# Sending tokens to expert slots earlier on GpSimd, and finding the owners of slots inside the experts' phase

## The chip, the cores and the metric

One core of one Trainium2 chip runs the whole program. The metric is the device time of one execution in microseconds (us). The time before is the median of three runs, 1738.12 us (1732.95 to 1739.13).

## The reference, cut to what matters

A residual stream `x` of 64 x 64 = 4096 tokens, 128 wide, in float32, goes through four layers. Each layer adds an attention-like update and then a mixture of 8 experts:

```
x = x + attention_k(layernorm(x), ctx)      # k = 0, 1, 3; k = 2 is a "depool" (normalise, project, mix)
x = x + experts_k(layernorm(x))             # softmax router, best expert (k = 0, 3) or best two (k = 1, 2)
```

Layer 1 also has a shared feed-forward of width 352 that every token passes: `y = sum_e w_e * expert_e(x) + shared(x)`. Nothing of this is altered by the change; only where and when some steps are issued.

## The kernel before, in words

The tokens are 32 tiles of 128 (`TILES`). The program has eight phases: attention 0 (`l0_attention`), experts 1, attention 2 (`l1_attention`), experts 3, depool 4, experts 5, attention 6 (`l3_attention`), experts 7. Each phase is one block: every engine has its own hand-written list of instructions with semaphore waits, and all engines meet at the end of the block. A row of the trace that names the line of a `Block()` (L1279, L1668, L590, L2485) as releaser is such a meeting.

**Routing.** During an attention phase the class `Dispatch` prepares the experts' phase. For each batch of two tiles GpSimd makes the normalised rows (`rstd_out`, L220 and L223; `rows_out`, L237), TensorE turns them and multiplies with the router (`turn` L258, `logits` L270), VectorE picks experts for a unit of tiles (`route`, L314 to L341), TensorE ranks tokens (`ranks`, L278 to L281), and VectorE turns ranks into rows of a DRAM table `slots` (`places`, L359 to L361, `dest`). The units are 8, 8, 8, 4 and 4 tiles, so unit 2 holds tiles 16 to 23, unit 3 tiles 24 to 27, unit 4 tiles 28 to 31. `scatter(pool, i)` (L247) then sends a tile's 128 rows to the table by an indirect DMA from GpSimd's queue: one DMA per tile with one expert per token, two with two experts (layers 1 and 2).

**Order on GpSimd.** `step_pool(j)` runs once per attention step j = 0 to 31: it sends up to `most` = 2 waiting tiles, and at even j it makes the rows of batch (j - 2) / 2, for which it waits for the updates of the first j tiles. A unit starts to be sent at step 13, 21, 29, 33 or 37 (`scatter_ready`). At steps 30 and 31 `most` is 0. `last_rows` makes the rows of batch 15, and `send_rest` sends all that is left, 14 tiles. In attention 0 and 6 this closes the attention phase. In attention 2 the object is handed to experts 3 (`behind`), and the 14 tiles, 28 DMAs, are sent at the start of that block. Attention 2's GpSimd also computes a reciprocal root for each tile's result, `y_rstd_out` (L1915, L1917), which VectorE's `update` (L1997 on) waits for.

**Owners.** When all tokens are counted, `owners` on VectorE (L368 to L387, 16 short dependent instructions) finds which expert owns each slot tile. It runs at the end of each attention phase, before the blocks meet. `first_slots` on SyncE waits for `owners` and for all sends to have landed (L397), then loads the first four slot tiles (L158), and goes on with the next.

**Experts 3** (`gated_experts_phase` with `L1_FFN`). TensorE runs the shared feed-forward of the first `front` = 4 of 8 groups of 512 tokens ahead of the slot tiles: for each group three units (`project_unit`, L687, two PSUM banks each out of four), ScalarE's Silu (L752), VectorE's product (`gate_unit`, L826), then the sum (`sum_shared`, L696), which VectorE adds to x (`add_shared`, L832). Then come 71 slot tiles (turn L656, project L668, sum L679), and last the shared groups that are left. VectorE copies each tile's expert weights (`weights`, L805); the first four copies stand before the first gate. In the last part VectorE also adds back the gathered answers of the first three groups (`update_x`, L843 to L850) that GpSimd gathers (L906). `update_x(g - front - 2)` comes after group g's gates, and what is left comes after the last `add_shared`.

Of the kernel before, what the change touches and what calls it, by code (L numbers as in the profile page):

```python
# [161 lines left out]
class Dispatch:  # L162
# [5 lines left out]
    def __init__(self, core, cfg, io, loaded, sb, m, units, turned_ps, small_ps):  # L168
# [35 lines left out]
        self.scattered = list(core.scattered_before)  # L204
        for b in range(self.batches):
            core.scattered_before[b % ROW_BUFS] += m * cfg.top * 16
        self.waiting = []

    def tokens_t(self, b):
        if self.cfg.shared:  # L210
# [153 lines left out]
    def owners(self, dve):  # L364

        core, cfg, V, link = self.core, self.cfg, self.core.nc.vector, self.step
        tiles = cfg.tiles
        link(V.tensor_tensor(self.shift[:, :], core.counts[:, :], self.io["regions"], ALU.add))  # L368
        link(V.tensor_scalar(self.rounded[:, :], core.counts[:, :], (P - 1) / 2, ROUND, ALU.add, ALU.add))
# [63 lines left out]
        for i in range(self.FIRST_LATE, self.LAST_WINDOW):  # L433
            self.window_pe(pe, i)

    def after_dve(self, dve):
        for i in range(self.FIRST_LATE, self.LAST_WINDOW):
            self.window_dve(dve, i)
            self.behind_window_dve(dve, i)
        self.owners(dve)  # L440

    def scatter_ready(self, j, most):
# [6 lines left out]

    def step_pool(self, pool, j, updated, most):  # L450

        for i in self.scatter_ready(j, most if j < TILES - 2 else 0):
            self.scatter(pool, i)
        if j % 2 == 0 and j >= 2:
            pool.wait_ge(updated[0], updated[1] + j)
            self.rstd_out(pool, (j - 2) // 2)
            self.rows_out(pool, (j - 2) // 2)
# [3 lines left out]
        self.rstd_out(pool, self.batches - 1)  # L461
        self.rows_out(pool, self.batches - 1)

    def send_rest(self, pool):

        for n in range(TILES, TILES + 10):
            for i in self.scatter_ready(n, TILES):
                self.scatter(pool, i)

    def ends_phase(self, on_pool=True):  # L470
        steps = self.step.value - self.at["route_step"]
# [83 lines left out]
def gated_experts_phase(core, cfg, io, loaded, behind=None):  # L555
# [34 lines left out]
    with ExitStack() as local:  # L590
# [191 lines left out]
        def _(dve):  # L782
# [75 lines left out]
            for s, v in loaded:  # L858
                dve.wait_ge(s, v)
            link = Link(dve, done["route_step"], at["route_step"])  # L860
            for r in range(HIDDEN):
                weights(r)
            for g in range(front):
                for c in range(units):
                    gate_unit(g, c)
                    if c == 1 and g > 0:
                        add_shared(g - 1)
            if front:
                add_shared(front - 1)
            for r in range(tiles):  # L870
# [19 lines left out]
        @block.gpsimd  # L890
        def _(pool):
            if behind is not None:
                behind.send_rest(pool)
            if not here:
                return
            pool.wait_ge(done["ways_back"], at["ways_back"] + 1)
            for b in range(2):
                pool.wait_ge(core.y_stored[b], (stored[b] + len(range(b, groups, 2))) * 16)
            for g in range(here):
                buf = g % GATHER_BUFS  # L900
                if g >= GATHER_BUFS:
                    pool.wait_ge(done["x_updated"], at["x_updated"] + g - GATHER_BUFS + 1)
                for t in range(GT):
                    for k in range(top):
                        i = g * GT + t
                        nc.gpsimd.indirect_dma_start(y_back(g, t, k), None, core.answers[0:tiles * P, :],  # L906
                                                     bass.IndirectOffsetOnAxis(ap=core.back[:, k, i:i + 1], axis=0))\
                            .then_inc(core.gathered[buf], 16)

        @block.sync  # L910
        def _(sp):
# [9 lines left out]
            for s in range(groups):  # L921
                if s + SLOT_BUFS < groups:
# [3 lines left out]
                sp.dma_start(core.answers[s * GN:s * GN + n, :].rearrange("(t p) d -> p t d", p=P),  # L926
                             y_sb[:, s % 2, 0:n].rearrange("p (t d) -> p t d", d=D)).then_inc(core.y_stored[s % 2], 16)

    for b in range(2):
        core.stored_before[b] += len(range(b, groups, 2))  # L930
    for s in range(groups):
# [337 lines left out]
def l0_attention(core, io, loaded, to, arrived=None):  # L1269
# [9 lines left out]
    with ExitStack() as local:  # L1279
# [239 lines left out]
        @block.gpsimd  # L1519
        def _(pool):  # L1520
            for kind in kinds:
                for semaphore in kind.semaphores.get("Pool", ()):
                    pool.sem_inc(semaphore, HEADROOM)
            updated = done["updated"], at["updated"]
            nc.gpsimd.memset(zeros[:, :], 0.0).then_inc(core.zeros_ready, 1)
            pool.wait_ge(done["cleared"], at["cleared"] + 1)
            for i in range(2):
                tokens.rstd_out(pool, i)
            for j in range(-4, TILES + 1):
                if tile(j + 6):  # L1530
                    tokens.rstd_out(pool, j + 6)
                if j == NE + 4:
                    pool.wait_ge(core.slots_cleared, NE * 16)
                if tile(j - 1):
                    dispatch.step_pool(pool, j - 1, updated, 2)
            dispatch.last_rows(pool, updated)
            dispatch.send_rest(pool)

        @block.vector
        def _(dve):  # L1540
# [115 lines left out]
def l1_attention(core, io, loaded, to, arrived=None):  # L1656
# [11 lines left out]
    with ExitStack() as local:  # L1668
# [239 lines left out]
        def _(pool):  # L1908
# [15 lines left out]
            for j in range(-3, TILES + 2):  # L1924
# [4 lines left out]
                if tile(j + AHEAD1 + Y_BUFS):  # L1929
                    arrivals.gather(pool, j + AHEAD1 + Y_BUFS)  # L1930
                if tile(j - 1):
                    dispatch.step_pool(pool, j - 1, updated, 2)
            dispatch.last_rows(pool, updated)

        @block.vector
        def _(dve):
# [75 lines left out]
            for j in range(-3, TILES + 2):  # L2012
# [13 lines left out]
                if tile(j + 1):  # L2026
                    sums(j + 1)
                    scale_p(j + 1)
            dispatch.after_dve(dve)

    dispatch.ends_phase()
    arrivals.ends_phase()
    one, two = TILES, 2 * TILES
    core.attention_signals.phase_ends({
# [441 lines left out]
def l3_attention(core, io, loaded, to, arrived=None):  # L2476
# [8 lines left out]
    with ExitStack() as local:  # L2485
# [229 lines left out]
        def _(pool):  # L2715
# [11 lines left out]
                if tile(j - 1):  # L2727
                    dispatch.step_pool(pool, j - 1, updated, 2)
            dispatch.last_rows(pool, updated)
            dispatch.send_rest(pool)  # L2730

        @block.vector
        def _(dve):
# [86 lines left out]


L0_FFN = Experts("l0f", 512, ACT.Gelu, top=1, b1=True, b2=True, br=True)
L1_FFN = Experts("l1f", 176, ACT.Silu, top=2, gated=True, shared=352, front=4, gathered_here=3)
L2_FFN = Experts("l2f", 256, ACT.Silu, top=2, gated=True, br=True)
L3_FFN = Experts("l3f", 256, ACT.Relu, top=1, b1=True, b2=True, br=True, times_prob=True)
EVERY_FFN = (L0_FFN, L1_FFN, L2_FFN, L3_FFN)
# [266 lines left out]
```

## Time and profile before

| what | us |
|---|---|
| median of three runs | 1738.12 |
| the profiled execution's own time | 1731.33 |
| its span, first to last instruction | 1729.5 |
| mean granted TensorE clock over the span | 0.888 |
| busy: TensorE matmul / VectorE / ScalarE / GpSimd | 1369.2 / 1065.5 / 766.3 / 622.2 |

The profiled execution is one run; its time is 6.8 us under the median of the three timed runs. The phases run one after another, so a shorter stretch between two meetings moves everything behind it forward. An engine's busy share over the whole span says little here: the stretches around the changes of phase have engines that wait for one another.

### The profile page before, as it was taken

The page shows a single profiled execution, that of the slowest core. Times are in us where ns is not written, and L with a number is a line of the kernel's source. Part 1 is how long each engine was busy: PE and PEld are TensorE (multiplying, and loading weights), DVE is VectorE, ACT ScalarE, POOL GpSimd, SP SyncE. Part 2 cuts the span into 40 slices and gives each one's busy share as a digit, 9 for nine tenths or more (in the row PEclk, how much of TensorE's full clock was granted, in tenths as well). Part 3 has the DMA queues.
Part 4 walks back from the last instruction along what each step waited for, and adds up shares of the span by engine and source line. Part 5 has one row for each costly group of instructions (what it writes and reads, how often), then busy time and mean ns, then how long its engine had stood idle before and what let it go on. Part 6 is the DMA issues. An engine that isn't in the chain of part 4 may idle for free. (4 is left out here: it accounts for less than half of the span.)

```text
span 1729.5 us, 47809 instructions
## 1 busy us (share of the span) xinstructions
PE 1369.2 (79%) x16850; PEld 1146.1 (66%) x16850; DVE 1065.5 (62%) x3171; ACT 766.3 (44%) x2096; POOL 622.2 (36%) x853
## 2 busy tenths in 40 slices
PE   5999388699999999997779934626974999994670
PEld 4877278577777777886479724526973777773560
DVE  5888443266667667676457476654555999984312
ACT  3556044344444444442136434413433888882330
POOL 2456400313233532413500366570006457434006
PEclk9999599899999999998789966657996999996795
DMA  9940111220000100000123263112322211100123
GB/s 338 381 123 17 39 44 45 58 83 16 16 16 16 34 18 19 29 5 8 35 77 103 68 173 87 51 52 67 92 74 53 87 38 49 31 24 27 58 63 96
DMA packets 126071, 117.15 MB, mean 68 GB/s; under 512 B 23824, under 2 KB 114832, under 8 KB 124560
## 3 DMA queue, kind: packets, MB, share of 16 engines
q1 hardware_dynamic: 111104, 87.71, 16.0%
q0 software_dynamic: 12288, 25.19, 5.0%
q8 instruction: 142, 2.33, 0.6%
q10 hardware_dynamic: 2448, 1.19, 0.2%
q14 instruction: 89, 0.73, 0.1%
HBM read 67.61 MB, written 46.42 MB: 66 GB/s over the span
## 5 line engine op out<-in xcount | busy, mean ns | idle before, releaser
L247 POOL DMA_INDIRECT slots<-rows,dest x192 | 188.0, 979 | 81.9 <-issue 53.9
L1775 PEld LDWEIGHTS l1a_t_ps<-l1a_ctx,s_l1a_w_k 128*128 128x128 f32 x1024 | 118.4, 194 | 25.2 <-issue 25.2
L1775 PE MATMUL l1a_t_ps<-l1a_ctx,s_l1a_w_k 128*128 128x128 f32 x1024 | 124.4, 280 | 0.0
L1765 PE MATMUL l1a_vo_ps<-s_l1a_w_v,l1a_ctx 128*64 128x512 f32 x512 | 116.9, 598 | 0.0
L503 POOL DMA_INDIRECT l3a_y_back<-answers,back x64 | 64.2, 1003 | 135.4 <-DMA answers<-y_sb 119.4
L2673 ACT ACTIVATE l3a_probs<-l3a_s_ps,l3a_least 128x128 f32<-128x128 f32 x384 | 102.3, 406 | 1.0 <-DVE l3a_least L2746 1.0
L1874 ACT ACTIVATE l1a_kt<-l1a_t_ps,s_l1a_null_k 128x512 f32<-128x512 f32 x64 | 44.0, 687 | 129.2 <-PE l1a_t_ps L1775 129.2
L237 POOL TENSOR_SCALAR rows<-x_tok,mean_var,rstd 128x128 f32<-128x128 f32 x96 | 83.9, 881 | 5.2
L2565 PEld LDWEIGHTS l3a_t_ps<-ident,l3a_probs 128*128 128x128 f32 x512 | 60.5, 149 | 34.8 <-issue 20.8
L2666 ACT ACTIVATE l3a_pt<-l3a_t_ps 128x512 f32<-128x512 f32 x128 | 71.0, 607 | 27.4 <-PE l3a_t_ps L2565 26.5
L2746 DVE TENSOR_REDUCE l3a_least<-l3a_s_ps 128x8 f32<-128x1024 f32 x64 | 74.7, 1210 | 7.7 <-PE l3a_s_ps L2578 7.5
L503 POOL DMA_INDIRECT l1a_y_back<-answers,back x32 | 33.8, 1055 | 126.2 <-POOLq L968 120.0
L2565 PE MATMUL l3a_t_ps<-ident,l3a_probs 128*128 128x128 f32 x512 | 73.7, 290 | 5.5 <-DVE l3a_v_all L2762 4.9
L668 PE MATMUL l2f_h_ps<-l2f_xs_t,l2f_w_here 128*128 128x128 f32 x568 | 76.6, 280 | 0.7 <-DVE l2f_w_here L805 0.7
L1765 PEld LDWEIGHTS l1a_vo_ps<-s_l1a_w_v,l1a_ctx 128*64 128x64 f32 x512 | 33.9, 136 | 60.1 <-issue 60.0
L668 PEld LDWEIGHTS l2f_h_ps<-l2f_xs_t,l2f_w_here 128*128 128x128 f32 x568 | 70.8, 196 | 1.1 <-ACT l2f_xs_t L733 1.1
L1811 PE MATMUL l1a_y_ps<-s_l1a_w_o,l1a_ot 128*128 128x128 f32 x512 | 65.6, 283 | 2.4 <-DVE l1a_y_sb L1997 2.4
L1915 POOL TENSOR_SCALAR l1a_y_var<-l1a_y_mv 128x1 f32<-128x1 f32 x32 | 7.3, 229 | 165.8 <-DVE l1a_y_mv L1988 165.8
L2619 PE MATMUL l3a_o_ps<-l3a_v_all,l3a_pt 128*64 128x9 f32 x2048 | 65.4, 204 | 1.1 <-ACT l3a_pt L2666 1.1
L1070 ACT ACTIVATE l0f_hid_t<-l0f_h_ps,l0f_bias 128x128 f32<-128x128 f32 x156 | 44.3, 370 | 49.5 <-PE l0f_h_ps L1019 49.5
L2619 PEld LDWEIGHTS l3a_o_ps<-l3a_v_all,l3a_pt 128*64 128x64 f32 x2048 | 62.5, 138 | 5.1 <-issue 1.6
L1170 POOL DMA_INDIRECT l3f_y_back<-answers,back x32 | 30.2, 944 | 98.0 <-DMA answers<-y_sb 88.6
(465 smaller groups left out, 3762.5 us busy)
## 6 DMA issues: line engine op xcount, KB each, us to landing
slots<-l0a_zeros SPq DMA_DIRECT2D x8, 2112.0 KB, 12.3
xs<-slots SPq DMA_DIRECT2D x220, 64.0 KB, 1.9
answers<-y_sb SPq DMA_DIRECT2D x52, 256.0 KB, 2.3
l0a_ctx<-in_ctx_t SPq DMA_DIRECT2D x32, 128.0 KB, 7.5
l1a_ctx<-in_ctx_t SPq DMA_DIRECT2D x32, 128.0 KB
l2d_ctx<-in_ctx_tok SPq DMA_DIRECT2D x8, 512.0 KB, 5.6
slots<-rows,dest POOLq DMA_INDIRECT x192, 2.2
l3a_v_all<-in_l3a_ctx_v SPq DMA_DIRECT2D x64, 36.0 KB
```

The source lines that it names most:

```text
L237: ins = core.nc.gpsimd.tensor_scalar(self.rows[:, b % ROW_BUFS, t, :], core.x[:, i, :], core.mean_var[:, i, 0:1], core.rstd[:, i:i + 1], A ...
L247: core.nc.gpsimd.indirect_dma_start(core.slots[:, :], bass.IndirectOffsetOnAxis(ap=core.dest[:, k, i:i + 1], axis=0), self.rows[:, b % ROW ...
L503: core.nc.gpsimd.indirect_dma_start(self.y_back[:, i % Y_BUFS, k, :], None, core.answers[0:self.cfg.tiles * P, :], bass.IndirectOffsetOnAx ...
L668: mm = mmul(h_ps[:, bank, c * P:(c + 1) * P], w_here[:, r % HIDDEN, c * P:(c + 1) * P], xs_t[:, s % 2, t * P:(t + 1) * P], start=True, sto ...
L1765: mm = mmul(vo_ps[h * S:(h + 1) * S, b, :, :], ctx_sb[:, i % SLOTS, half, b * S:(b + 1) * S], io["w_v"][:, half, h * 512:(h + 1) * 512], s ...
L1775: mm = mmul(bank_of("keys", i, half)[:, c * P:(c + 1) * P], io["w_k"][:, part, col:col + P], ctx_sb[:, i % SLOTS, part, :], start=(part == ...
L1811: mm = mmul(y, ot[:, i % 2, h, m, :], io["w_o"][:, h * HALF + m, :], start=(h + m == 0), stop=(h * HALF + m == PAIRS1 - 1))
L2565: mm = nc.tensor.transpose(t_ps[:, r % 2, h * P:(h + 1) * P], probs[:, r * BANK_HEADS + h, :], core.ident[:, :])
L2619: mm = mmul(o_view[b * S:(b + 1) * S, h, :], pt[:, h, b * S:(b + 1) * S], v_all[:, j % SLOTS, b, h, :], start=True, stop=True)
L2666: A.activation(pt[:, heads_of(r), :], t_ps[:, r % 2, :], ACT.Copy).then_inc(done["pt_ready"], 1)
L2673: ins = A.activation(probs[:, n, :], s_ps[:, r, h, :], ACT.Exp, scale=-1.0, bias=least[:, n:n + 1])
L2746: V.tensor_reduce(least[:, 8 * n:8 * n + 8], s_ps[:, banks, :, :].rearrange("p r h k -> p (r h) k"), AX, ALU.min).then_inc(done["lowest"], 1)
```

## The change

1. `step_pool` sends at every step, up to `most` tiles; before it sent nothing at steps 30 and 31. Attention 2 passes 2 up to step 29 and 1 for steps 30 and 31.
2. `send_rest` becomes `send_up_to(end)`. Attention 0 and 6 still send all that is left behind `last_rows`. Attention 2 now sends tiles 20 to 23 there, inside its own block, and experts 3 begins with tiles 24 to 31.
3. In attention 2 `owners` is taken out of the block; experts 3 runs it on VectorE behind the gates of the first shared group.
4. In experts 3 the first four weight copies move behind the gates of the front groups, and `front` goes from 4 to 3, so five shared groups come last.

```diff
@@ class Dispatch
-        self.waiting = []
+        self.waiting, self.sent = [], 0
@@ owners
+        link.eng = dve
-    def after_dve(self, dve):
+    def late_batches_dve(self, dve):
         for i in range(self.FIRST_LATE, self.LAST_WINDOW):
             self.window_dve(dve, i)
             self.behind_window_dve(dve, i)
+
+    def after_dve(self, dve):
+        self.late_batches_dve(dve)
         self.owners(dve)
@@ step_pool
-        for i in self.scatter_ready(j, most if j < TILES - 2 else 0):
+        for i in self.scatter_ready(j, most):
             self.scatter(pool, i)
+            self.sent = i + 1
...
-    def send_rest(self, pool):
-
-        for n in range(TILES, TILES + 10):
-            for i in self.scatter_ready(n, TILES):
-                self.scatter(pool, i)
+    def send_up_to(self, pool, end):
+
+        for i in range(self.sent, end):
+            self.scatter(pool, i)
+        self.sent = end
@@ gated_experts_phase, VectorE
-            for r in range(HIDDEN):
-                weights(r)
             for g in range(front):
                 for c in range(units):
                     gate_unit(g, c)
                     if c == 1 and g > 0:
                         add_shared(g - 1)
+                if g == 0 and behind is not None:
+                    behind.owners(dve)
+            for r in range(HIDDEN):
+                weights(r)
@@ gated_experts_phase, GpSimd
-                behind.send_rest(pool)
+                behind.send_up_to(pool, TILES)
@@ l0_attention and l3_attention, GpSimd
-            dispatch.send_rest(pool)
+            dispatch.send_up_to(pool, TILES)
@@ l1_attention, GpSimd and VectorE
-                    dispatch.step_pool(pool, j - 1, updated, 2)
+                    dispatch.step_pool(pool, j - 1, updated, 2 if j < TILES - 1 else 1)
             dispatch.last_rows(pool, updated)
+            dispatch.send_up_to(pool, TILES - 8)
...
-            dispatch.after_dve(dve)
-
-    dispatch.ends_phase()
+            dispatch.late_batches_dve(dve)
+
@@ end of gated_experts_phase
+    if behind is not None:
+        behind.ends_phase()
@@ configurations
-L1_FFN = Experts("l1f", 176, ACT.Silu, top=2, gated=True, shared=352, front=4, gathered_here=3)
+L1_FFN = Experts("l1f", 176, ACT.Silu, top=2, gated=True, shared=352, front=3, gathered_here=3)
```

## Rows read from the trace of the kernel before

**Rows 1.** SyncE's own waits from 810 to 900 us: total, times, longest (us).

```profile
SPq L397 <- DMA slots<-rows,dest: 37.1, 4, 22.1
```

**Rows 2.** All sends, by their source line: duration in ns min/median/max.

```profile
L247 POOL DMA_INDIRECT slots<-rows,dest x192: 954/958/1227, 97.2 to 1594.9; - x192
```

**Rows 3.** Timeline, end of attention 0, three engines: start, length (us).

```profile
174.83 0.23 POOL L220 TENSOR_SCALAR l0a_route_var<-mean_var 128x2 f32<-128x2 f32 x1 [1.71 <-DVE mean_var L1243]
...
183.80 1.09 POOL L247 DMA_INDIRECT slots<-rows,dest  x1 [0.18 <-DVE dest L361]
...
195.37 0.17 DVE L387 TENSOR_SCALAR owner_out<-l0a_route_owner 1x39 int32<-1x39 f32 x1
...
200.35 0.96 POOL L247 DMA_INDIRECT slots<-rows,dest  x1 [0.30 <-issue]
203.66 11.03 SPq L158 DMA_DIRECT2D xs<-slots  x10
```

**Rows 4.** Timeline, end of attention 6, GpSimd and SyncE.

```profile
1578.34 1.09 POOL L247 DMA_INDIRECT slots<-rows,dest  x1 [0.18 <-DVE dest L361]
...
1594.90 0.95 POOL L247 DMA_INDIRECT slots<-rows,dest  x1 [0.31 <-issue]
...
1597.97 17.36 SPq L158 DMA_DIRECT2D xs<-slots  x14
```

**Rows 5.** Timeline of GpSimd, end of attention 2 and start of experts 3.

```profile
804.07 0.23 POOL L220 TENSOR_SCALAR l1a_route_var<-mean_var 128x2 f32<-128x2 f32 x1 [1.80 <-DVE mean_var L1243]
...
806.89 0.23 POOL L1915 TENSOR_SCALAR l1a_y_var<-l1a_y_mv 128x1 f32<-128x1 f32 x1
...
816.85 1.61 POOL L237 TENSOR_SCALAR rows<-x_tok,mean_var,rstd 128x128 f32<-128x128 f32 x2
834.34 1.08 POOL L247 DMA_INDIRECT slots<-rows,dest  x1 [15.87 <-POOLq L1668]
...
868.56 0.95 POOL L247 DMA_INDIRECT slots<-rows,dest  x1 [0.30 <-issue]
```

**Rows 6.** Timeline of VectorE, end of attention 2: a unit's places, first and last of `owners`.

```profile
784.14 0.17 DVE L361 CAST dest<-dest_f 128x16 uint32<-128x16 f32 x1
...
827.79 0.16 DVE L368 TENSOR_TENSOR l1a_route_shift<-counts,s_regions 128x8 f32<-128x8 f32 x1
...
833.13 0.18 DVE L387 TENSOR_SCALAR owner_out<-l1a_route_owner 1x71 int32<-1x71 f32 x1
```

**Rows 7.** Timeline of TensorE, VectorE and SyncE over the front of experts 3.

```profile
833.79 9.73 PE L687 MATMUL l1f_h_ps<-shared_t,w_in 128*128 128x512 f32 x16 [7.47 <-PEq L1668]
...
844.19 0.69 DVE L826 TENSOR_TENSOR l1f_shared_hid<-l1f_shared_act,l1f_h_ps 128x512 f32<-128x512 f32 x1 [1.03 <-ACT l1f_shared_act L752]
...
846.04 5.32 PE L687 MATMUL l1f_h_ps<-shared_t,w_in 128*128 128x512 f32 x12
851.19 2.84 PE L696 MATMUL l1f_y_ps<-w_out,l1f_shared_hid 128*128 128x128 f32 x24
...
866.82 2.92 PE L696 MATMUL l1f_y_ps<-w_out,l1f_shared_hid 128*128 128x128 f32 x24 [1.50 <-DVE l1f_shared_hid L826]
...
871.60 17.42 SPq L158 DMA_DIRECT2D xs<-slots  x16
877.37 1.12 PE L656 MATMUL l1f_x_ps<-ident,xs 128*128 128x128 f32 x4 [7.63 <-DMA xs<-slots]
```

**Rows 8.** Stretches of experts 3: length, then busy time of PE, PEld, DVE, ACT, POOL, granted clock, DMA.

```profile
877.30:973.90 96.60, 94.25 (x782) 92.04 (x783) 67.57 (x217) 56.12 (x178) 0.00 (x0) 0.97 0.32 94
...
878.00:884.00 6.00, 5.31 (x28) 4.91 (x27) 1.88 (x6) 2.24 (x8) 0.00 (x0) 0.55 0.20 58
```

**Rows 9.** Timeline of TensorE and VectorE, end of experts 3.

```profile
973.16 0.71 PE L679 MATMUL l1f_y_ps<-w_out,l1f_hid_t 128*128 x4 [0.21 <-issue]
...
1003.23 0.69 DVE L826 TENSOR_TENSOR l1f_shared_hid<-l1f_shared_act,l1f_h_ps 128x512 f32<-128x512 f32 x1 [0.43 <-ACT l1f_shared_act L752]
...
1008.68 2.31 DVE L843 SCALAR_TENSOR_TENSOR x_tok<-l1f_y_back,share,x_tok 128x128 f32<-128x128 f32 x8 [0.65 <-DMA l1f_y_back<-answers,back]
...
1011.94 0.38 DVE L850 BATCH_NORM_AGGREGATE mean_var<-l1f_stats 128x2 f32<-128x6 f32 x4
```

More of the change, by code:

```diff
@@ L2729, in _ @@
             dispatch.last_rows(pool, updated)
-            dispatch.send_rest(pool)
+            dispatch.send_up_to(pool, TILES)
         @block.vector
```

## The prediction

> **What bounds the kernel now.** The whole span is a string of phases, so I looked only at the changes of phase that the diff touches. I first read the waits of SyncE's queue, because it loads the slots: around the start of experts 3 its wait for the sends to land is the longest thing on it [rows 1]. Then I read the timelines of GpSimd, VectorE, SyncE and TensorE there, to see which of them ends last. In attention 0 the owners are found at 195.54, but the last send is issued until 201.31 and the first slot load starts at 203.66 [rows 3]. In attention 6 the last send ends at 1595.85 and the load starts at 1597.97 [rows 4]. In experts 3 the last of 28 sends ends at 869.51, the load starts at 871.60, and TensorE, which had finished its front at 869.74, turns the first slot tile at 877.37 after 7.63 us of waiting for that load [rows 5, 7]. So in all three places GpSimd's string of sends sets the next stage. In attention 2 it is VectorE that ends the block: `owners` runs from 827.79 to 833.31, and experts 3 starts on TensorE at 833.79, while GpSimd has nothing to do from 818.46 [rows 5, 6, 7].
>
> **Price of a send.** Sends in a row follow each other every 1.264 us: 13 intervals from 1578.34 to 1594.90 come to 16.56 less the first one's 0.13 extra [rows 4]; a single one is 0.96 [rows 2], the first of a run 1.09 and 1.39 to the next.
>
> **Attention 0.** Steps 30 and 31 now send two tiles each, so the string behind `last_rows` is 10 long instead of 14. Four sends leave it: 4 x 1.264 = 5.06 us. Against this, the two sends of step 30 stand before the rows of batch 14, whose first instruction was at 174.83 [rows 3]; GpSimd had sent step 29's until about 173.1, so they run until about 175.6 and push the rows by 0.8. The rows of batch 15 are made at 180.9 as before, since there was idle time, so this costs nothing. The places of unit 4 are ready before the seventh send of the string, so no new wait. `owners` ends well before the new end of the string, 196.3, and covers nothing. Gain 5.05.
>
> **Attention 6.** The same four sends, in steps with idle time of several us before and after. The string starts at 1578.34 as before and is 5.06 shorter. Gain 5.05.
>
> **Attention 2, its end.** (a) Step 30 sends one tile, two DMAs, behind the y_rstd of tile 29, which ended at 802.27 (804.07 less 1.80 idle [rows 5]). They take 0.18 + 1.39 + 0.96 = 2.5 and end at 804.8, so the rows of batch 14 slip from 804.07 by 0.8, and the y_rstd of tile 30 behind them, from 806.89, as well [rows 5]. VectorE's last two updates wait for it in turn, so this is on the path: cost 0.8. Step 31's two DMAs fit between two y_rstd's, which stand over 6 us apart: nothing. Unit 2's places were written at 784.3 [rows 6], so no send waits. (b) VectorE now ends with the late batches, 827.8 + 0.8 = 828.6. (c) GpSimd's last rows end at 818.46 + 0.8 = 819.2 and 8 sends follow: 0.17 + 1.39 + 6 x 1.264 + 0.96 = 10.1, until 829.3. So GpSimd becomes the last of the block, 0.7 behind VectorE. From VectorE's end to TensorE's start was 0.48; taken for GpSimd too, experts 3 starts at 829.8 instead of 833.79. The trace shows no block that ends on a send still in flight; at least nothing is added, at most the 2.1 us that a last send takes to be seen landed (869.51 to 871.60 [rows 5, 7]). I take nothing, since other engines start 0.5 behind the last instruction, and keep 2.1 for the range.
>
> **Experts 3, the slots' side.** GpSimd's first send was 1.03 behind the block's last instruction, so now at 830.35. 16 sends: 1.39 + 14 x 1.264 + 0.96 = 20.0, until 850.4. The load starts 2.1 later, 852.5, and TensorE could turn the first tile 5.8 later (871.60 to 877.37 [rows 7]), at 858.3. The slot rows are there: `owners` ends before 845.
>
> **Experts 3, TensorE's side.** The front was 833.79 to 869.74, 35.95. A group costs (866.82 - 851.19) / 2 = 7.82 [rows 7]. Three groups: 28.1. Now `owners` stands behind the third gate, which ended at 843.16 (844.19 less 1.03), that is 9.4 from the start. It is 5.5 long [rows 6], to 14.9. Behind it is the fourth gate (was at 10.4), which frees the banks of the sixth unit. The sixth unit was projected at 846.04 + 1.77 = 847.8, 14.0 from the start; it now waits for 14.9 + 0.7 + 0.1 = 15.7. Cost 1.7, at least 0, at most the whole 5.5. The four weight copies moved behind the last gate run beside TensorE's last sum (2.9 long, and the turn and ScalarE's copy behind it): nothing; without that cover at most 4 x 0.75 = 3.0 less that. Front 29.8, so it ends at 859.6, 1.3 after the slots are there. The front becomes the bound, and the slots start at 859.6 instead of 877.37: gain 17.8.
>
> **Clock.** TensorE waited 7.6 us before the first slot tile, and from 878 to 884 its granted clock was 0.55, nearly all at the lower of its levels, 1.2 GHz; over the 96.6 us of the slots it was 0.97 [rows 8]. Without the wait it comes warm from the front. The first group took 877.37 to 883.17, 5.8, where a later one takes 5.0 and the warm start needs about 4. I take 1.5, bounds 0 and 2. SyncE's loads of the next groups come 4.4 apart and stay ahead.
>
> **The tail.** One shared group more after the slots: TensorE's part grows by 7.82. Before, VectorE ended 38.45 behind the last slot sum (973.87 to 1012.32), held by the third `update_x`, which started only at 1008.68 [rows 9]. Now that update stands before the last `add_shared`: the last gate ends 30.05 + 7.82 = 37.9 behind the last slot sum (1003.92 before), its answers had landed at 34.8, the update takes 3.64 until 41.5, then `add_shared` 0.7: 42.3. Cost 3.9, at most the whole 7.82.
>
> **Sum.** 5.05 + 5.05 + 17.8 + 1.5 - 3.9 = 25.5 (the 4.0 of the earlier start and the 0.8 are in the 17.8). The profiled execution's 1731.33 becomes 1705.8; the median of the runs shown is 6.8 above it, and from the median I forecast 1712.6. About 0.5%, 8.7 us, is what a measurement here can tell from no change.
>
> **A rule weighed.** In attention 0 fourteen sends run beside VectorE's routing and `owners`, and the last is as long as any, 0.96, the longest of all 192 being 1.23 [rows 2, 3]; I price sends beside VectorE at no extra. The Trainium skill, page "SBUF — State Buffer", section "SBUF: two separate sides", says that GpSimd cannot write its DMA descriptors while VectorE runs a copy that takes both ports, and this change puts more sends beside VectorE. By the page's figures (620 ns alone, 3100 ns overlapped) 24 sends would give an estimate of some 60 us more. The trace speaks against it.
>
> **Rivals.**
> 1. *Given back in experts 3* (0.12). The tail costs the whole 7.82 and `owners` stalls TensorE for its whole 5.5: gain 25.5 - 3.9 - 3.8 = 17.8, 1720.3. For: the shared part is busy on TensorE throughout. Against: VectorE's late update before, and two units of slack in the banks.
> 2. *Sends in the way* (0.06). Each early pair delays the update chain by its full 2.5 in steps 30 and 31 of three attentions, 15 us: gain 10.5, 1727.6. Against: idle rows beside those steps.
> 3. *Sends held off by VectorE* (0.03). Sends beside VectorE's work take the longest seen, 0.27 more; on 24 sends of the second layer 6.5, of which 1.3 is covered: gain about 20, 1718. This is the page's rule at the size that rows allow.
> 4. *The clock* (0.03), the other side. TensorE runs from 829.8 without the pause and is granted the low level through the slots' stage. There 0.23 a matmul (18 in 4.2) stands against 0.14: 1.7 times as long, 0.4 us lost per us. It decides from 60 us at low clock on; over all 96.6 at 0.55 the time would be 0.7 x 96.6 = 68 longer, about 1780. Against: 0.97 granted over just that stretch.
> 5. *No effect* (0.02): something else ends SyncE's wait, the sends only leave earlier. 1738 less little. Against: rows 1.
>
> **Chances.** The forecast 0.74; the rivals 0.26. Range 1704 to 1721: below, the lowest run shown less 28; above, rival 1. Faster by over 0.5%: 0.91; within: 0.05; slower: 0.04.
>
> **What would show it.** After: 10 sends behind `last_rows` in attention 0 and 6; attention 2's block ended by GpSimd near 829.3 less 5; a wait of TensorE of some 1.7 us in the first shared group's wake; no wait for the slot load and a clock of 1.00 at the first slot tile; experts 3 ended by `add_shared`. Wrong, if TensorE still waits for the load, if the gap behind the last send of attention 2 is over 1 us, or if the tail is over 43 us.

## The result, and the profile after

The changed kernel takes 1717.29 us (median of 4 runs, 1712.77 to 1718.45), the kernel before 1736.33 us in the same comparison (4 runs, 1732.95 to 1739.13). The ratio is 0.9886, 95% interval 0.9859 to 0.9914: some 19 us faster (15 to 24). The forecast was 1712.6 and 25.5 us. The direction and most of the mechanism were right; one term, the earlier start of experts 3, was worth nothing.

| profiled execution | before | after |
|---|---|---|
| its own time / span | 1731.33 / 1729.5 | 1718.43 / 1716.6 |
| TensorE's mean granted clock | 0.888 | 0.891 |
| start to start: attention 0 | 207.89 | 206.45 |
| experts 1 and attention 2 | 625.75 | 627.28 |
| experts 3 | 179.03 | 165.74 |
| depool 4 / experts 5 | 168.64 / 109.03 | 168.76 / 109.08 |
| attention 6 | 313.69 | 311.53 |
| experts 7 to the end | 125.47 | 127.76 |

A phase is counted here from VectorE's first instruction in it. Only experts 3 shows the change at first sight, with 13.3 us. The two profiled spans lie only 12.9 us apart, less than the medians do: whole attention phases differ by some us between executions of the same code, as will be seen, so what the change does at their ends has to be read there by itself.

**End of attention 0 and of attention 6**, the timelines of GpSimd and SyncE after (start, length, what; in brackets the idle time ahead). They answer to [rows 3] and [rows 4].

```profile
184.48 0.25 POOL L220 TENSOR_SCALAR l0a_route_var<-mean_var 128x2 f32<-128x2 f32 x1
...
187.41 1.09 POOL L247 DMA_INDIRECT slots<-rows,dest  x1 [0.18 <-POOL rows L237]
...
198.94 0.95 POOL L247 DMA_INDIRECT slots<-rows,dest  x1 [0.31 <-issue]
...
202.24 11.02 SPq L158 DMA_DIRECT2D xs<-slots  x10
...
1565.25 0.23 POOL L220 TENSOR_SCALAR l3a_route_var<-mean_var 128x2 f32<-128x2 f32 x1 [4.51 <-DVE mean_var L1252]
...
1568.18 1.09 POOL L247 DMA_INDIRECT slots<-rows,dest  x1 [0.18 <-POOL rows L237]
...
1579.70 0.96 POOL L247 DMA_INDIRECT slots<-rows,dest  x1 [0.30 <-issue]
...
1582.78 17.35 SPq L158 DMA_DIRECT2D xs<-slots  x14
```

Ten sends stand in each string, where there were 14. From the last batch's first instruction (L220) to the next phase, attention 0 took 180.90 to 207.89 before and takes 184.48 to 206.45 now: 26.99 and 21.97, 5.0 us less. Attention 6: 1575.44 to 1604.03 and 1565.25 to 1588.84, 28.59 and 23.59, again 5.0 less.

**End of attention 2, start of experts 3**, GpSimd and VectorE after, the answer to [rows 5] and [rows 6]. L1677 as releaser is the meeting of the engines; the line is that of the `with` around the phase, a few dozen lines above its `Block()`, and so are the lines that the text ahead of the prediction calls lines of a `Block()`.

```profile
799.95 1.07 POOL L247 DMA_INDIRECT slots<-rows,dest  x1 [0.19 <-issue]
801.32 0.98 POOL L247 DMA_INDIRECT slots<-rows,dest  x1 [0.30 <-issue]
802.32 0.25 POOL L220 TENSOR_SCALAR l1a_route_var<-mean_var 128x2 f32<-128x2 f32 x1
...
816.95 1.08 POOL L247 DMA_INDIRECT slots<-rows,dest  x1 [0.18 <-POOL rows L237]
...
825.90 0.95 POOL L247 DMA_INDIRECT slots<-rows,dest  x1 [0.30 <-issue]
...
826.21 0.17 DVE L361 CAST dest<-dest_f 128x8 uint32<-128x8 f32 x1
833.73 0.19 DVE L858 TENSOR_TENSOR l1f_gap<-best,next_best 128x32 f32<-128x32 f32 x1 [7.35 <-PEq L1677]
...
834.42 0.96 POOL L247 DMA_INDIRECT slots<-rows,dest  x1 [7.57 <-POOLq L1677]
...
853.74 0.96 POOL L247 DMA_INDIRECT slots<-rows,dest  x1 [0.30 <-issue]
```

Here is the surprise. VectorE's last instruction in attention 2 ends at 826.38 and GpSimd's last send at 826.85, and no engine does anything in the trace until 833.73. That is 6.88 us behind the last send.

**Front of experts 3**, TensorE, VectorE and SyncE after, the answer to [rows 7]:

```profile
833.88 9.93 PE L692 MATMUL l1f_h_ps<-shared_t,w_in 128*128 128x512 f32 x16 [9.06 <-PEq L1677]
...
843.36 0.16 DVE L369 TENSOR_TENSOR l1a_route_shift<-counts,s_regions 128x8 f32<-128x8 f32 x1
...
848.77 0.18 DVE L388 TENSOR_SCALAR owner_out<-l1a_route_owner 1x71 int32<-1x71 f32 x1
...
849.61 3.70 PE L692 MATMUL l1f_h_ps<-shared_t,w_in 128*128 128x512 f32 x8 [1.40 <-DVE l1f_shared_hid L831]
...
856.80 7.34 SPq L158 DMA_DIRECT2D xs<-slots  x7
863.68 0.60 PE L661 MATMUL l1f_x_ps<-ident,xs 128*128 128x128 f32 x4
```

TensorE starts where it started before (833.79), waits 1.40 us for the gate behind `owners`, and turns the first slot tile at 863.68 without a wait for the load. Before, that turn stood at 877.37 behind 7.63 us of waiting.

**Slots' stage and tail**, windows and VectorE's timeline after, the answer to [rows 8] and [rows 9]:

```profile
863.60:957.20 93.60, 91.85 (x785) 89.40 (x784) 68.24 (x218) 56.94 (x178) 0.00 (x0) 1.00 0.33 96
864.00:870.00 6.00, 5.31 (x47) 5.08 (x46) 3.69 (x12) 3.79 (x12) 0.00 (x0) 1.00 0.20 58
```

```profile
994.91 2.31 DVE L848 SCALAR_TENSOR_TENSOR x_tok<-l1f_y_back,share,x_tok 128x128 f32<-128x128 f32 x8
...
998.46 0.66 DVE L837 TENSOR_TENSOR x_tok<-x_tok,l1f_y_ps 128x512 f32<-128x512 f32 x1
```

The granted clock is 1.00 over the whole stage (0.97 before, and 0.55 in its first six us). From the first turn to the end of the last slot sum the stage takes 93.4 us (863.68 to 957.08) instead of 96.5. The tail is closed by `add_shared`, 42.04 us behind the last slot sum.

### The profile page after: what moved, and what is told of

Read it like the earlier page. It is cut to its first block and busy times, and to the rows that moved or that the text cites. A ratio compares the mean times of both kernels' runs of the same rounds, so it can differ in the third digit from the quotient of the medians.

```text
span 1716.6 us, 47809 instructions
## 1 busy us (share of the span) xinstructions
PE 1369.6 (80%) x16850; PEld 1144.4 (67%) x16850; DVE 1065.1 (62%) x3171; ACT 767.4 (45%) x2096; POOL 623.2 (36%) x853
```

## The experiments

The question was the gap of 6.88 us. My theory A: it is a step that GpSimd takes when its block is closed, behind the DMAs that it has issued in the block. Theory B: it is the landing of the sends, or an end of some other engine that the profile doesn't show. All ratios below are to runs of the kernel before that were made beside them, with their 95% intervals; the changed kernel has 0.9886 by the same measure. Two ratios are compared by their difference, with both intervals in mind.

### The block of attention 2 without GpSimd's closing step

```diff
@@ l1_attention
-        block = local.enter_context(nc.Block())
+        block = local.enter_context(nc.Block(no_gpsimd_drain=True))
```

> The changed kernel with the block of attention phase 2 alone closed without GpSimd's closing step (an option of the block; nothing else is changed). In the changed kernel experts' phase 3 started 6.9 us behind GpSimd's last send. Theory A: that gap is a closing step of GpSimd, behind the DMAs that it issued in the block. Then VectorE (826.4 us) and GpSimd (826.9) set the end, the gap is at most 1 us, experts' phase 3 and its slots start 6 to 6.5 us earlier, and the time is 1711 us (1717.3 - 6.4). Theory B: the gap is the sends' landing, or another engine's end that the profile doesn't show. Then the gap stays between 6 and 7 us and the time is 1717 us.

Measured: 1709.18 us (1705.55 to 1713.75), ratio 0.9838 (0.9809 to 0.9867). GpSimd and VectorE in its timeline:

```profile
822.52 0.96 POOL L247 DMA_INDIRECT slots<-rows,dest  x1 [0.30 <-issue]
...
822.82 0.17 DVE L361 CAST dest<-dest_f 128x8 uint32<-128x8 f32 x1
823.39 0.19 DVE L858 TENSOR_TENSOR l1f_gap<-best,next_best 128x32 f32<-128x32 f32 x1 [0.39 <-PEq L1677]
...
824.07 0.96 POOL L247 DMA_INDIRECT slots<-rows,dest  x1 [0.59 <-issue]
```

The last send of the block (822.52) and the first of experts 3 (824.07) stand 0.59 us apart, and VectorE starts 0.39 us behind its last instruction. The whole gap is gone, and with it the time that was missing: theory A. By the ratios the kernel is 8.3 us faster than the changed one, with 7 us either way; in the two traces experts 3 starts 5.1 us earlier behind experts 1 (622.18 and 627.28) and the slots 6.1 (651.1 and 657.2), for the 6.4 expected. That the step waits for the landing among other things can't be told from this kernel; the third experiment bears on it. (The traces stand some us apart in absolute time because attention 0 took 201.21 us in this one and 206.45 in the changed kernel's.)

### All blocks without it

The same edit at each `Block()` of the kernel.

> As the first, with all blocks of the kernel (attention, the phase between, experts) closed without GpSimd's closing step. Theory A: behind attention 0, the phase ahead of experts' phase 5 and attention 6 SyncE still issues four slot loads, the last of them some 0.5, 3 and 2.4 us ahead of the present starts, so these give some 0.3, 2.5 and 2.4 us beside the 6.4 of attention 2: 1706 us. Theory B: no change in any of the four, 1717 us. A third case: the closing step is only moved, to GpSimd's next DMA or to the end of the kernel; then the phases start earlier, but the next phase's first send or the kernel's end is late by as much, and the time is 1717 us.

Measured: 1703.73 us (1701.84 to 1710.11), ratio 0.9816 (0.9787 to 0.9845), the fastest kernel of this study, 2 us under the sum. By the ratios it is 12 us faster than the changed kernel, with 7 us either way, so a step that is only moved to another place, the third case, is out. In attention 6 GpSimd and SyncE end, and VectorE and TensorE of experts 7 start, so:

```profile
1568.15 0.96 POOL L247 DMA_INDIRECT slots<-rows,dest  x1 [0.30 <-issue]
...
1571.24 17.63 SPq L158 DMA_DIRECT2D xs<-slots  x16
...
1575.41 0.43 DVE L1142 TENSOR_TENSOR l3f_hits<-logit,best 128x256 f32<-128x256 f32 x1 [7.03 <-PEq L2494]
...
1576.58 1.09 PE L1017 MATMUL l3f_x_ps<-ident,xs 128*128 128x128 f32 x4 [13.59 <-DMA xs<-slots]
```

The gap behind the last send falls from 8.18 to 6.30 in attention 6, from 8.83 to 6.30 in the depool, and stays at 6.6 in attention 0. What is left I put down to the sends' landing and SyncE's four slot loads, which still belong to the block: from its first load to the next phase it takes 4.17 us here (1571.24 to 1575.41) and 6.06 in the changed kernel (1582.78 to 1588.84). But about 1 us of the gain is handed back: TensorE now waits for the first slot tile to land and turns it 1.17 us into the phase, instead of 0.25.

### All of layer 1's sends inside attention 2

```diff
@@ l1_attention, GpSimd
-            dispatch.send_up_to(pool, TILES - 8)
+            dispatch.send_up_to(pool, TILES)
```

> The changed kernel with all of layer 1's sends issued inside attention 2 (16 more DMAs there, none in experts' phase 3). GpSimd's last send then ends some 20 us later, near 847 us. What is read is the gap from there to the start of experts' phase 3, which was 6.9 us with 80 DMAs of GpSimd in the block. Theory A with a price for each DMA (8.2 us stood behind 96 DMAs in attention 6, 8.8 behind 104 in the phase ahead of experts' phase 5): 8.2 us, start near 855. Theory A with one fixed price: 6.9 us. Theory B, landing alone: some 2 us. The time is some 21 us above the changed kernel's, 1738 us, or 1733 by theory B.

Measured: 1737.81 us, in a single run, so that the gap counts here and not the time. GpSimd's last send and VectorE's next start:

```profile
844.66 0.95 POOL L247 DMA_INDIRECT slots<-rows,dest  x1 [0.30 <-issue]
...
853.80 0.19 DVE L858 TENSOR_TENSOR l1f_gap<-best,next_best 128x32 f32<-128x32 f32 x1 [28.86 <-PEq L1677]
```

The gap is 853.80 - 845.61 = 8.19 us, the 8.2 of a price for each DMA, not the 6.9 of a fixed one, and not the 2 of a landing, which has no reason to grow with what was issued long before. How many DMAs GpSimd issues in a block, the groups of the changed kernel's trace tell, here for attention 2, the depool and attention 6 in this order (times issued, then busy time and mean ns of one):

```profile
L247 POOL DMA_INDIRECT slots<-rows,dest x48 | 47.5, 990 | 13.6 <-issue 13.5 <-POOL rows L237 0.2
L508 POOL DMA_INDIRECT l1a_y_back<-answers,back x32 | 33.8, 1055 | 125.4 <-POOLq L977 119.3 <-issue 5.8 <-DVE mean_var L530 0.3
...
L247 POOL DMA_INDIRECT slots<-rows,dest x64 | 61.5, 961 | 29.3 <-issue 18.6 <-DVE dest L361 10.7
L2316 POOL DMA_INDIRECT l2d_y_back<-answers,back x40 | 39.3, 983 | 11.7 <-issue 11.7
...
L508 POOL DMA_INDIRECT l3a_y_back<-answers,back x64 | 64.2, 1002 | 135.5 <-DMA answers<-y_sb 119.4 <-issue 16.0
L247 POOL DMA_INDIRECT slots<-rows,dest x32 | 31.9, 997 | 8.9 <-issue 8.2 <-POOL rows L237 0.3 <-DVE dest L361 0.3
```

80 DMAs stand with a gap of 6.88, 96 with 8.18 (attention 6) and 8.19 (this kernel's attention 2), 104 with 8.83. From 80 to 96 that is 0.081 us for each, from 96 to 104 it is 0.081 again, and some 0.35 us beside. What counts is what was issued in the block itself: the depool's gap is 8.83 us with 52 DMAs of GpSimd in the block ahead of it (kernel before), with 40 (changed kernel), with 24 (this kernel) and with 48 (the one without the eight sends, below). Counts under 80 were not measured where this step ends a block, so that the line goes on below is an assumption.

### Four shared groups in front again

```diff
-L1_FFN = Experts("l1f", 176, ACT.Silu, top=2, gated=True, shared=352, front=3, gathered_here=3)
+L1_FFN = Experts("l1f", 176, ACT.Silu, top=2, gated=True, shared=352, front=4, gathered_here=3)
```

> The changed kernel with four groups of the shared expert in front again instead of three. TensorE's front takes some 7.5 us more (35.95 us of work in the kernel before and 1.4 us of wait for VectorE), so the slots start at 871.2 instead of 863.7; the tail has one group less, 38.5 us instead of 42.0. Expected 1717.3 + 7.5 - 3.5 = 1721 us. Rival: the fourth group in the tail wasn't the bound there, then the tail stays at 42 and the time is 1725 us.

Measured: 1722.66 us (1716.32 to 1726.27), ratio 0.9907 (0.988 to 0.9933). Its experts 3 takes 169.69 us, 3.95 more than the changed kernel's; the slots start 37.1 behind the phase's start instead of 29.95, and what follows is 3.2 shorter (132.6 and 135.8 from the first turn to the next phase). The trade was costed right.

### The kernel before, without the closing step

The edit of the second experiment, made to the kernel before.

> The kernel before the change, with all blocks closed without GpSimd's closing step. In attention 2 VectorE ends last there (owners, 833.1 us), 15 us behind GpSimd's last send, so nothing is gained at that place; behind attention 0, the phase ahead of experts' phase 5 and attention 6 it gives what the same edit gave to the changed kernel there. Theory A (the closing step took the expected gain of attention 2): the time is 1736.2 - 5.2 = 1731 us, and the change is worth 27 us between two kernels without the step (1703.7), close to the 25.5 that was forecast. Theory B (the change gives 19 us for other reasons): 1703.7 + 19 = 1723 us.

Measured: 1733.71 us (1728.18 to 1737.28), ratio 0.9995 (0.9983 to 1.0008). Nothing to speak of, where I expected 5.2 us. The gaps shrink here as they did above (to 6.31 us behind the depool and 6.29 in attention 6, 6.65 in attention 0), but the experts' phases behind them take longer: experts 5 110.46 instead of 109.03, experts 7 126.27 instead of 125.47. That leaves 2.5 - 1.4 = 1.1 and 1.9 - 0.8 = 1.1, some 2 us in place of 5.2, and within the interval (3 us at most). At those places about half of what the step takes covers a load for which TensorE then waits (its first turn stands 1.13 and 1.23 us into experts 5 and 7, behind a wait for `xs`, instead of 0.26). For the question it is clear all the same: between two kernels without the step the change is worth 0.9995 - 0.9816 = 0.0179, or 31 us. The two half-widths, 0.0013 and 0.0029, give 0.0032 together, 5.6 us, so 26 to 37 us; between the two profiled spans it is 27.2 (1727.9 and 1700.7). Theory B's 19 is out, and the sum's 25.5 is at the edge.

### The owners back in attention 2

```diff
@@ experts 3, VectorE
-                if g == 0 and behind is not None:
-                    behind.owners(dve)
@@ l1_attention, VectorE
-            dispatch.late_batches_dve(dve)
+            dispatch.after_dve(dve)
```

> The changed kernel with the owners of slots found at the end of attention 2 again (17 instructions of VectorE, 5.4 us), all else as changed. Theory A: VectorE then ends at 831.8 us, still ahead of the closing step's end at 833.7, so the start of experts' phase 3 does not move; its front has no stall for the owners and is 1.4 us shorter: 1716 us (1717.3 - 1.4), no slower than the changed kernel. Theory B (the moved owners are worth what they took): the phase starts 5 us later and the time is 1721 us.

Measured: 1708.93 us (1706.61 to 1714.42), ratio 0.986 (0.9838 to 0.9883). Not slower; by the ratios 4.5 us faster than the changed kernel (some 6 us either way) and 7.3 faster than its repetition below (some 5.5 either way). VectorE's last instruction of `owners` (16 of them in the trace, not 17) and the start of experts 3:

```profile
825.86 0.18 DVE L388 TENSOR_SCALAR owner_out<-l1a_route_owner 1x71 int32<-1x71 f32 x1
827.78 0.19 DVE L858 TENSOR_TENSOR l1f_gap<-best,next_best 128x32 f32<-128x32 f32 x1 [1.74 <-PEq L1673]
```

The owners end 1.74 us ahead of the meeting, which again stands 6.88 behind GpSimd's last send. So the traces confirm A: experts 3 starts 627.36 us behind experts 1 (627.28 with the owners moved), and the phase takes 164.98 instead of 165.74 (165.41 in the repetition). TensorE's front is 1.5 shorter, but the second slot tile then waits 0.64 for its load, so 0.8 of the expected 1.4 is left, or less. The rest of the difference in the medians lies in phases whose code is the same (attention 0 alone took 6.0 us less in this trace), and is not explained by this edit.

### The same without the closing step in attention 2

```diff
-        block = local.enter_context(nc.Block())
+        block = local.enter_context(nc.Block(no_gpsimd_drain=True))
```

> The changed kernel with the owners found at the end of attention 2 again and the block of attention 2 closed without GpSimd's closing step. Between this kernel and the one that only lacks the closing step there (1709 us) stands what the move of the owners is worth when nothing else holds the phase's end: VectorE ends 5.4 us later, the front of experts' phase 3 is 1.4 us shorter. Theory A (the closing step covered the owners' 5.4 us in the changed kernel): experts' phase 3 starts some 5 us later than without the step and with the owners moved, under 1 us behind VectorE's last owners' instruction, and the time is 1709 + 4 = 1713 us. Rival: the move is worth nothing in any case, 1708 to 1709 us.

Measured: 1715.08 us (1709.9 to 1719.88), ratio 0.9888 (0.9864 to 0.9912). Now the owners do end the block:

```profile
829.48 0.18 DVE L388 TENSOR_SCALAR owner_out<-l1a_route_owner 1x71 int32<-1x71 f32 x1
830.06 0.19 DVE L858 TENSOR_TENSOR l1f_gap<-best,next_best 128x32 f32<-128x32 f32 x1 [0.39 <-PEq L1673]
```

The start is 626.46 us behind experts 1's, 4.3 later than the 622.18 of the kernel that only lacks the step, and by the ratios the kernel is 0.0050, 8.7 us, slower (some 6.5 us either way). The move of the owners is a real gain, 3.6 us by the start of the slots in the two traces, and in the changed kernel as it stands the closing step covered all of it.

### The first part of the change alone

```diff
@@ kernel before, step_pool
-        for i in self.scatter_ready(j, most if j < TILES - 2 else 0):
+        for i in self.scatter_ready(j, most):
@@ l1_attention
-                    dispatch.step_pool(pool, j - 1, updated, 2)
+                    dispatch.step_pool(pool, j - 1, updated, 2 if j - 1 < TILES - 2 else 0)
```

> The kernel before with the first part of the change alone: steps 30 and 31 of attention 0 and 6 send four and two tokens; attention 2 and experts' phase 3 stay as they were. By the forecast's sum 5.05 us at each of the two: 1736.2 - 10.1 = 1726.1 us. Rival: the last steps of attention 6 pay for the sends (batch 14's rows came 1.6 us later behind batch 13's in the changed kernel's trace), then 1728 us or more.

Measured: 1726.92 us (1723.67 to 1730.46), ratio 0.9959 (0.9946 to 0.9973): 7 us (5 to 9). Both ends are 5.0 shorter, as forecast: 182.35 to 204.37 and 1570.55 to 1594.12 from the last batch's first row to the next phase. The rival is not seen. From the rows of batch 12 to those of batch 15 attention 6 takes 38.52 us here and 38.58 in the kernel before; the 40.0 of the changed kernel stands in a repetition of the kernel before as well (40.0, the last experiment). Over all profiles it is 38.5 to 41.2 with the earlier sends and 38.6 to 40.5 without, so that a cost of under 1 us can't be ruled out. But experts 7 takes 127.78 instead of 125.47, and that makes up most of what is missing.

### No sends behind attention 2's last result

```diff
@@ l1_attention, GpSimd
-            dispatch.send_up_to(pool, TILES - 8)
```

> The changed kernel without the eight sends behind attention 2's last result (72 DMAs of GpSimd in that block instead of 80, 24 sends in experts' phase 3 instead of 16). GpSimd ends near 816.7 us, its closing step (7.5 us behind 80 to 96 DMAs, by 0.08 us each some 6.2) near 823, so VectorE sets the end again at 826.4 and experts' phase 3 starts near 826.8, 7 us earlier. The slots are loaded 8 x 1.265 = 10.1 us later behind that start: 826.8 + 0.7 + 28.2 + 10.1 = 865.8 instead of 862.6 us, behind TensorE's front, which ends at 856.6. So the slots start at 865.8 instead of 863.7, and a wait for the load of 9 us stands at that place: 1719 us. Rival, landing or a fixed price that GpSimd pays beside VectorE's work: the same here; what would speak against both is a start at 833.

Measured: 1719.85 us (1714.38 to 1721.81), ratio 0.9918 (0.9902 to 0.9933). VectorE and GpSimd at the end of the block, and TensorE's first turn of slots:

```profile
811.03 1.61 POOL L237 TENSOR_SCALAR rows<-x_tok,mean_var,rstd 128x128 f32<-128x128 f32 x2
...
821.89 0.17 DVE L361 CAST dest<-dest_f 128x8 uint32<-128x8 f32 x1
822.38 0.19 DVE L858 TENSOR_TENSOR l1f_gap<-best,next_best 128x32 f32<-128x32 f32 x1 [0.32 <-PEq L1677]
...
823.08 1.08 POOL L247 DMA_INDIRECT slots<-rows,dest  x1 [10.44 <-POOLq L1677]
...
861.16 1.12 PE L661 MATMUL l1f_x_ps<-ident,xs 128*128 128x128 f32 x4 [8.34 <-DMA xs<-slots]
```

GpSimd is done at 812.64, 9.4 us ahead of VectorE, and the step doesn't show: the block ends 0.32 us behind VectorE. This is how it looked in the kernel before as well, where GpSimd ended 14.9 us ahead of the owners. The phase starts 7.4 us earlier (619.87 behind experts 1) but waits 8.34 for the load, about as forecast, with the clock low at the start again (0.59 granted over the first six us of the slots; the turn takes 1.12 instead of 0.60).

### Both kernels once more

> The changed kernel once more, for the spread between executions of identical code. Stages that the change does not touch (attention 0 before step 30, attention 2 before step 29) are expected to differ by some us; the gap behind GpSimd's last send of attention 2 is 6.9 us again, and TensorE's granted clock falls again to half for some 4 us in experts' phase 7, near the seventh turn. If that fall is chance, the clock stays at 1.0 there and the phase takes 125.5 us instead of 127.8. 1717 us.

> The kernel before once more, for the same purpose: experts' phase 7 takes 125.5 us again without a fall of the clock in it if the 2.3 us between the two kernels there belong to the change, and near 127.8 if they are chance. 1736 us.

Measured: 1718.96 us (1714.0 to 1720.89) for the changed kernel, ratio 0.9902 (0.988 to 0.9924); 1739.89 in one run of the kernel before. The gap in attention 2 is 6.88 again. Attention 0 takes 209.23 us in the repeated changed kernel and 213.87 in the repeated kernel before; over all profiles it is 200.42 to 209.23 with the shorter tail and 207.89 to 213.87 without, with the same code up to step 30 in all. Attention 6 takes 308.5 to 314.0 in the nine profiles with the shorter tail and the closing step, and 313.7 and 316.7 in the two of the kernel before. Such differences of some us between executions of one code are why single stages can't be compared by their whole length.

Experts 7 is different. It takes 125.47 and 125.81 us in the two profiles of the kernel before, and 127.0 to 128.7 in those nine; with the shorter tail and without the closing step it took 125.29. So some 2 us there, 1.2 to 3.2 from profile to profile, come with the shorter tail ahead of the phase. The form in which they come varies: I expected the clock to fall near the seventh turn again, and it fell elsewhere. First the kernel before, the changed kernel and its repetition over the same stretch of the phase, 12.0 to 17.1 us behind its start, then the changed kernel near the seventh turn (length; busy time of PE, PEld, DVE, ACT, POOL; granted clock; DMA):

```profile
1616.03:1621.13 5.10, 4.95 (x39) 4.72 (x38) 0.40 (x2) 2.15 (x8) 0.00 (x0) 0.87 0.14 40
```

```profile
1600.84:1605.94 5.10, 5.10 (x33) 5.10 (x33) 0.29 (x1) 1.71 (x6) 0.00 (x0) 0.68 0.15 40
...
1638.84:1642.84 4.00, 4.00 (x26) 4.00 (x26) 0.00 (x0) 1.28 (x5) 0.00 (x0) 0.64 0.33 100
```

```profile
1602.84:1607.94 5.10, 5.10 (x28) 5.10 (x27) 0.29 (x1) 1.54 (x6) 0.00 (x0) 0.55 0.14 37
```

Over the first 70 us of the phase the granted clock is 0.89 and 0.88 in the two profiles of the changed kernel (0.86 to 0.89 in the nine), and 0.90 to 0.93 in the other four: somewhat more of it at the lower level, 1.2 GHz. In the stretches shown TensorE is busy all the time (5.10 of 5.10, 4.00 of 4.00). Near the seventh turn of the changed kernel four matmuls take 1.07 us where they take 0.61 at 2.4 GHz; a fall at about that place, 50 us into the phase, stands in seven of the nine profiles and in none of the other four. Ahead of the phase TensorE had been idle for 14.6 us in the nine and for 19.6 in the kernel before. A shorter pause alone doesn't explain it: in the kernel without any closing step it is 13.6 us, the first turn comes 0.9 later, and the phase takes 125.29. Why the shorter tail has this effect is open; no run was made for it.

## Why the prediction was right, and where it was wrong

- **Price of a send, attention 0 and 6: right.** 5.05 forecast for each, 5.0 measured at both, in the changed kernel and with the first part alone.
- **Attention 2 (a), 0.8 for step 30's sends: right.** The rows of batch 14 start 0.02 behind the two sends, and VectorE's wait for the y_rstd behind them grew from 1.41 to 2.19.
- **Attention 2 (c), "at least nothing is added, at most the 2.1 us that a last send takes to be seen landed": this step failed.** 6.88 us are added behind the last send, 6.4 more than the 0.5 that I took and over the bound. It wasn't the landing but GpSimd's closing of a block in which it had issued 80 DMAs. GpSimd was last by 0.5 us, near the 0.7 of the forecast. Counted from the start of experts 1, experts 3 starts 1.5 us later (627.28 and 625.75) where 4.0 earlier was forecast, and the slots 12.2 earlier (669.5 and 657.2), not 17.8. The text had named this sign: a gap of over 1 us.
- **The row that could have told.** "The trace shows no block that ends on a send still in flight" was true but looked at the wrong thing. Attention 0 and 6 both end with GpSimd's sends and then SyncE's loads. From SyncE's first load [rows 3, 4] to the next phase (207.89 and 1604.03) it is 4.23 us in attention 0, behind 32 DMAs of GpSimd, and 6.06 in attention 6, behind 96. The same four loads stand in both, so 1.8 us of the second were something else. Reading the two side by side would have shown it, and I didn't.
- **Experts 3, TensorE's side: right.** Front 29.8 us as forecast (833.88 to 863.68), with a wait of 1.40 for the 1.7 costed, and no wait for the load.
- **Clock: right in kind, too small.** The first group takes 3.4 us (863.68 to 867.08) for 5.8, a gain of 2.4 where 1.5 was taken and 2 was the bound. The whole stage is 3.1 shorter, but the other 0.7 is not shown to be the clock's: from the second group on the stage takes 89.5 to 91.1 us in the eight profiles whose granted clock is 1.00 from the first turn on, and 90.1 to 90.9 in the four of the old order, where it is 0.50 to 0.53 over the first six us.
- **Tail: right.** 42.04 behind the last slot sum for 42.3, closed by `add_shared`; it costs 3.6, where rival 1 had 7.8.
- **Not in the forecast:** experts 7 takes some 2 us more, with TensorE's clock lower in parts of it. Rival 4 had the clock in another phase, and there it went the other way.

Together, by the traces: 5.0 + 5.0 - 1.5 (attention 2) + 13.3 (experts 3) - 2.3 (experts 7) = 19.5 us, against 19.0 in the medians and 17.0 in the repetition. The sum leaves out the parts of attention 0 and 6 whose code is the same; with them the two spans differ by 12.9. The 1.5 is the least certain term: from the start of experts 1 to that of experts 3 it is 624.8 to 626.3 us in four profiles with the old attention 2, and 627.3 to 628.6 in the four where the closing step ends it behind 80 DMAs. The forecast was 6.5 too high: 5.5 at the end of attention 2 by the traces, 6.4 by the gap alone. The larger gain of experts 3 (13.3 for 11.4) and the loss in experts 7 about cancel. The other rivals are out: `owners` stalled TensorE for 1.4 and not for 5.5; the rows of batch 14 come 0.8 late in attention 0 and in attention 2, not 2.5, and in attention 0 the next batch is only 0.1 late. One small slip in the text: the lowest run before, 1732.95, less 28 is 1705, not the 1704 of the range.

In the weighed rule the trace decides again: in experts 3 sixteen sends run beside VectorE's gates and owners, and but for one of 1.33 us they take 0.95 or 0.96. Over the whole changed kernel 161 of the 192 sends run beside an instruction of VectorE, and their median is 0.958 us, as is that of the other 31. In the kernel before, three sends ran beside VectorE's float32 copies of the weights (L805), and took 1.08 (the first of a run), 0.96 and 0.96. The stall of the Trainium skill's page "SBUF — State Buffer", section "SBUF: two separate sides", is not seen at these sends.

## What to carry to other kernels

Before work is given to the last moments of a block on GpSimd, read the gap behind its last DMA at every block's end, beside the number of DMAs that it issued in it: whatever it costs to close the block has been hidden by an engine that ends later, and it shows in full as soon as GpSimd is last. Shortening one engine's tail is worth only the distance to the next thing that ends the block. And where the closing step can be left out, do both together: here the owners' move is worth nothing with the step, and some 4 us without it. What the step guards no run here shows; in this kernel what reads the sends' rows waits for their landing itself (SyncE at L398).

## What was not expected of the hardware

Closing a block costs GpSimd a time that grows with the DMAs that it has issued in it: 6.88 us behind 80, 8.18 behind 96, 8.83 behind 104, and nothing that can be seen once the step is left out (0.59 us from the last send of one block to the first of the next). And a phase whose own code was not touched became 1.2 to 3.2 us longer, in nine profiles of nine, although TensorE's pause ahead of it was shorter (14.6 us for 19.6), and over its first 70 us the granted clock was 0.86 to 0.89 where the other four profiles had 0.90 to 0.93.
